# Latent attention in a fused block: four transfers of expert weights and the first splits take new places in the written-out orders

## The diff under test

The four written-out orders are replaced by others with the same stages. On ScalarE the first split stands behind the scores of pair 0 instead of behind heads 1, and the ten splits spread over the rest of the pairs; on GpSimd the first low part stands behind the first scaled probabilities instead of first. TensorE and VectorE have the same stages in a partly different sequence. In SyncE's queue quad 0 now stands behind the query weights of pair 3, quad 1 behind those of pair 5, quads 2 and 3 behind those of pair 7; the shared weights and quads 4 to 15 follow. Each quad is 768 KB, the query weights of one pair 448 KB, the shared weights 321 KB. No arithmetic changes and no bytes are added.

```diff
--- before.py
+++ after.py
@@ -145,36 +145,38 @@
 
 
 
-PE_LATENT = (("heads", 0), ("heads", 1), ("spread", 0), ("queries", 0), ("queries", 1), ("rest_queries", 0),
-             ("rest_queries", 1), ("heads", 2), ("fold", 13), ("heads", 3), ("fold", 14), ("queries", 2),
-             ("rest_reduced", 0), ("queries", 3), ("reduced", 0), ("rest_queries", 2), ("rest_queries", 3), ("heads", 4),
-             ("reduced", 1), ("scores", 0), ("queries", 4), ("rest_reduced", 1), ("heads", 5), ("rest_queries", 4),
-             ("scores", 1), ("reduced", 2), ("fold", 15), ("rest_reduced", 2), ("heads", 6), ("scores", 2), ("turned", 0),
-             ("rest_reduced", 3), ("queries", 5), ("rest_queries", 5), ("reduced", 3), ("values", 0), ("scores", 3),
-             ("output", 0), ("turned", 1), ("rest_reduced", 4), ("queries", 6), ("heads", 7), ("rest_queries", 6),
-             ("reduced", 4), ("values", 1), ("reduced", 5), ("scores", 4), ("rest_reduced", 5), ("turned", 2),
-             ("queries", 7), ("rest_queries", 7), ("values", 2), ("reduced", 6), ("scores", 5), ("rest_reduced", 6),
-             ("output", 1), ("turned", 3), ("output", 2), ("rest_reduced", 7), ("reduced", 7), ("scores", 6), ("turned", 4),
-             ("scores", 7), ("values", 3), ("turned", 5), ("output", 3), ("values", 4), ("turned", 6), ("values", 5),
-             ("output", 4), ("turned", 7), ("output", 5), ("values", 6), ("values", 7), ("output", 6), ("output", 7))
-ACT_LATENT = (("heads", 0), ("heads", 1), ("split", 0), ("split", 1), ("heads", 2), ("fold", 13), ("split", 2), ("split", 3),
-              ("heads", 3), ("fold", 14), ("split", 4), ("reduced", 0), ("split", 5), ("heads", 4), ("split", 6),
-              ("split", 7), ("scores", 0), ("reduced", 1), ("heads", 5), ("split", 8), ("split", 9), ("scores", 1),
-              ("reduced", 2), ("fold", 15), ("heads", 6), ("scores", 2), ("reduced", 3), ("values", 0), ("scores", 3),
-              ("heads", 7), ("reduced", 4), ("values", 1), ("reduced", 5), ("scores", 4), ("values", 2), ("reduced", 6),
-              ("scores", 5), ("reduced", 7), ("scores", 6), ("values", 3), ("scores", 7), ("values", 4), ("values", 5),
-              ("values", 6), ("values", 7))
-POOL_LATENT = (("low", 0), ("queries", 0), ("low", 1), ("queries", 1), ("low", 2), ("low", 3), ("queries", 2), ("low", 4),
-               ("scaled", 0), ("queries", 3), ("low", 5), ("scaled", 1), ("queries", 4), ("low", 6), ("scaled", 2),
-               ("queries", 5), ("scaled", 3), ("low", 7), ("queries", 6), ("low", 8), ("low", 9), ("scaled", 4),
-               ("scaled", 5), ("scaled", 6), ("scaled", 7))
+PE_LATENT = (("heads", 0), ("heads", 1), ("spread", 0), ("heads", 2), ("queries", 0), ("queries", 1), ("rest_queries", 0),
+             ("rest_queries", 1), ("fold", 13), ("heads", 3), ("fold", 14), ("queries", 2), ("rest_queries", 2),
+             ("reduced", 0), ("rest_reduced", 0), ("heads", 4), ("queries", 3), ("rest_reduced", 1), ("scores", 0),
+             ("rest_queries", 3), ("reduced", 1), ("queries", 4), ("heads", 5), ("reduced", 2), ("scores", 1),
+             ("rest_queries", 4), ("rest_reduced", 2), ("heads", 6), ("reduced", 3), ("fold", 15), ("scores", 2),
+             ("rest_reduced", 3), ("turned", 0), ("queries", 5), ("rest_queries", 5), ("values", 0), ("reduced", 4),
+             ("scores", 3), ("rest_reduced", 4), ("turned", 1), ("queries", 6), ("rest_queries", 6), ("heads", 7),
+             ("scores", 4), ("rest_reduced", 5), ("turned", 2), ("queries", 7), ("rest_queries", 7), ("reduced", 5),
+             ("values", 1), ("scores", 5), ("output", 0), ("output", 1), ("turned", 3), ("rest_reduced", 6), ("reduced", 6),
+             ("reduced", 7), ("values", 2), ("scores", 6), ("rest_reduced", 7), ("turned", 4), ("scores", 7), ("values", 3),
+             ("turned", 5), ("output", 2), ("values", 4), ("output", 3), ("turned", 6), ("output", 4), ("values", 5),
+             ("turned", 7), ("output", 5), ("values", 6), ("values", 7), ("output", 6), ("output", 7))
+ACT_LATENT = (("heads", 0), ("heads", 1), ("heads", 2), ("fold", 13), ("heads", 3), ("fold", 14), ("reduced", 0),
+              ("heads", 4), ("reduced", 1), ("scores", 0), ("split", 0), ("heads", 5), ("split", 1), ("split", 2),
+              ("reduced", 2), ("scores", 1), ("heads", 6), ("split", 3), ("fold", 15), ("split", 4), ("reduced", 3),
+              ("scores", 2), ("split", 5), ("values", 0), ("split", 6), ("split", 7), ("reduced", 4), ("scores", 3),
+              ("split", 8), ("split", 9), ("heads", 7), ("scores", 4), ("reduced", 5), ("values", 1), ("scores", 5),
+              ("reduced", 6), ("values", 2), ("reduced", 7), ("scores", 6), ("values", 3), ("scores", 7), ("values", 4),
+              ("values", 5), ("values", 6), ("values", 7))
+POOL_LATENT = (("queries", 0), ("queries", 1), ("queries", 2), ("queries", 3), ("scaled", 0), ("low", 0), ("queries", 4),
+               ("scaled", 1), ("low", 1), ("low", 2), ("scaled", 2), ("queries", 5), ("low", 3), ("scaled", 3),
+               ("queries", 6), ("scaled", 4), ("low", 4), ("low", 5), ("scaled", 5), ("low", 6), ("scaled", 6), ("low", 7),
+               ("scaled", 7), ("low", 8), ("low", 9))
 DVE_LATENT = (("queries", 0), ("queries", 1), ("queries", 2), ("scores", 0), ("queries", 3), ("sums", 0), ("scores", 1),
               ("queries", 4), ("sums", 1), ("scores", 2), ("turned", 0), ("queries", 5), ("sums", 2), ("scores", 3),
-              ("turned", 1), ("sums", 3), ("queries", 6), ("scores", 4), ("turned", 2), ("queries", 7), ("sums", 4),
+              ("turned", 1), ("queries", 6), ("sums", 3), ("scores", 4), ("turned", 2), ("sums", 4), ("queries", 7),
               ("scores", 5), ("turned", 3), ("sums", 5), ("scores", 6), ("turned", 4), ("scores", 7), ("sums", 6),
               ("turned", 5), ("sums", 7), ("turned", 6), ("turned", 7))
 
 FIRST_REDUCED = {p: min(("rest_reduced", "reduced"), key=lambda stage: PE_LATENT.index((stage, p))) for p in range(HP)}
+
+QUADS_BEHIND = ((), (), (), (0,), (), (1,), (), (2, 3))
 
 SPLIT_AT = {q - 1: q for q in range(AHEAD, QUADS)}
 
@@ -494,9 +496,11 @@
             sp.dma_start(c_sb[:, CONSTS_EARLY:], consts[:, CONSTS_EARLY:]).then_inc(c2_in, 16)
             for p in range(HP):
                 sp.dma_start(query_raw[:, p * QRW:(p + 1) * QRW], query_w[p]).then_inc(query_in[p], 16)
+                for q in QUADS_BEHIND[p]:
+                    sp.dma_start(quad(q), experts[q]).then_inc(e_in[q], 16)
             sp.dma_start(sh_sb[:], shared).then_inc(sh_in, 16)
             raw = range(OWN_QUADS, OWN_QUADS + RAW_QUADS)
-            for q in range(QUADS):
+            for q in range(OWN_QUADS, QUADS):
                 if q in raw:
 
                     sp.wait_ge(wq_ready, KD + 1)
```

## What the kernel has to compute

```python
# part 3: latent attention; DIM_Q, H, K, D_C, D_CQ, R = 256, 16, 128, 64, 192, 64
q_hk = (hidden_q @ Wq.T).reshape(Bv, Sv, H, K)
q_big = jnp.einsum('bshk,hkq->bshq', q_hk, w_kc_q)
q_big = _apply_rope(q_big, sin_q[None, :, None, :], cos_q[None, :, None, :])
kv_r = _apply_rope(kv_c, sin_k[None], cos_k[None])
q_r = jnp.einsum('bshq,hqr->bhsr', q_big, W_qr)
k_r = jnp.einsum('bld,hdr->bhlr', kv_r, W_kr)
scores = jnp.einsum('bhsr,bhlr->bhsl', q_r, k_r)
attn = jax.nn.softmax(scores, axis=-1)
ctx_c = jnp.einsum('bhsl,bld->bhsd', attn, kv_r)
ctx_lat = jnp.einsum('bhsd,hkd->bhsk', ctx_c, w_kc_kv)
return ctx_lat.transpose(0, 2, 1, 3).reshape(Bv, Sv, H * K) @ Wo.T

# part 4: every expert on every token, weighted by the top 8 of a softmax
def body(acc, xs):
    wgu, wd, w_e = xs
    g, u = jnp.split(jnp.dot(h, wgu.T), 2, axis=-1)
    eo = jnp.dot(jax.nn.silu(g) * u, wd.T)
    return (acc + eo * w_e[:, None], None)

# the whole
x = x + tanh(g_xattn[0]) * L0_xattn(layernorm(x), ctx_512)
x = x + tanh(g_ffn[0]) * L0_ffn(layernorm(x))
x = x + tanh(g_xattn[1]) * L1_xattn(layernorm(x), ctx_512)   # part 3
x = x + tanh(g_ffn[1]) * L1_ffn(layernorm(x))                # part 4
```

## Baseline

| | us |
|---|---|
| median of 3 runs | 135.12 (134.41 to 145.64) |
| profiled execution, its own time | 134.51 |
| its span (slowest core) | 132.7, cores 130.8 to 132.7 |
| PE busy | 117.7 (89%) |
| DVE busy | 84.0 (63%) |
| ACT busy | 77.5 (58%) |
| POOL busy | 54.1 (41%) |
| DMA queue of the large transfers | 24.89 MB, 59.1% of 16 engines' span |

### Its profile

The page is one execution under the profiler, slowest core; times in us unless marked ns, Lnnn a source line. Parts: engine busy times, 40 slices in busy tenths (PEclk is TensorE's granted clock), DMA queues, the critical chain, the costliest instruction groups (busy, mean ns, idle before and its releaser), DMA issues.

```text
span 132.7 us, 2615 instructions; the slowest of 8 cores (130.8 to 132.7 us)
## 1 busy us (share of the span) xinstructions
PE 117.7 (89%) x884; PEld 86.1 (65%) x884; DVE 84.0 (63%) x203; ACT 77.5 (58%) x191; POOL 54.1 (41%) x96
## 2 busy tenths in 40 slices
PE   6989899997989019999999969979999999999991
PEld 2345578644677019776786746758688888888880
DVE  0757978759837500378869966257559878878521
ACT  4257999969761056397444155239297677677230
POOL 5581989693330049878999835020000000000000
PEclk9999999999999965899999999999999999999999
DMA  3999999999999999999999995000000000000001
GB/s 111 147 310 294 316 328 311 359 309 310 329 318 338 311 350 356 330 331 274 281 307 346 348 325 200 4 0 2 5 2 0 0 0 5 0 0 0 0 0 40
DMA packets 6348, 25.21 MB, mean 190 GB/s; under 512 B 704, under 2 KB 1472, under 8 KB 6080
## 3 DMA queue, kind: packets, MB, share of 16 engines
q1 hardware_dynamic: 6048, 24.89, 59.1%
q10 hardware_dynamic: 288, 0.16, 0.4%
HBM read 24.92 MB, written 0.13 MB: 189 GB/s over the span
## 4 chain that ended last, share of the span: by engine, by line
PE 56%; SPq 19%; DMA 15%; DVE 4%; issue 2%; ACT 2%; ACTq 0%
PE pair_bank L1279 17%; DMA own_quads<-experts 15%; PE pair_bank L1304 10%; SPq L496 10%; SPq L483 5%; PE pair_bank L1127 4%; PE pair_bank L1197 3%; PE pair_bank L1144 3%; PE pair_bank L1224 3%; PE pair_bank L1209 3%; PE pair_bank L1293 3%; PE pair_bank L1233 2%; PE pair_bank L1172 2%; PE pair_bank L1151 2%; PE pair_bank L1179 1%
## 5 line engine op out<-in xcount | busy, mean ns | idle before, releaser
L1127 PE MATMUL pair_bank<-hT,query_raw 128*128 128x128 f32 x64 | 9.6, 300 | 6.6 <-ACT q_heads L801 6.0
L1127 PEld LDWEIGHTS pair_bank<-hT,query_raw 128*128 128x128 f32 x64 | 8.5, 208 | 7.6 <-issue 7.6
L1572 DVE TENSOR_TENSOR act_u<-silu,pair_bank 128x256 f32<-128x256 f32 x16 | 6.7, 421 | 8.9 <-ACT silu L854 8.1
L1507 DVE TENSOR_TENSOR own_cos<-pair_bank,c_sb 128x384 f32<-128x384 f32 x8 | 4.5, 558 | 12.3 <-PE pair_bank L1151 10.5
L793 ACT ACTIVATE probs_all<-pair_bank,lneg 128x256 f32<-128x256 f32 x16 | 7.5, 473 | 7.4 <-DVE lneg L1518 7.4
L854 ACT ACTIVATE silu<-pair_bank,rstd 128x256 f32<-128x256 f32 (+1 forms) x17 | 7.8, 467 | 6.8 <-PE pair_bank L1279 6.7
L946 PE MATMUL pair_bank<-filler 128*128 128x512 bf16 x25 | 8.6, 503 | 1.3 <-POOL filler L518 1.3
L640 POOL TENSOR_SCALAR probs_all<-probs_all,linv 128x256 f32<-128x256 f32 x16 | 7.5, 478 | 5.0 <-DVE linv L1524 5.0
L864 ACT COPY actT<-pair_bank 128x256 f32<-128x256 f32 x16 | 6.0, 376 | 4.5 <-PE pair_bank L1293 3.6
L423 POOL TENSOR_TENSOR own_low<-own_quads,w_high 128x256 fp32r<-128x256 f32 x12 | 8.4, 730 | 0.0
L720 ACT ACTIVATE probs_all<-masked,negmax 128x256 f32<-128x256 f32 x16 | 6.9, 499 | 1.9 <-DVE negmax L1379 1.7
(11 more groups left out here) (248 smaller groups left out, 327.8 us busy)
## 6 DMA issues: line engine op xcount, KB each, us to landing
fold_raw<-experts SPq DMA_DIRECT2D x6, 768.0 KB, 25.1
fold_raw<-fold_w SPq DMA_DIRECT2D x8, 512.0 KB, 16.9
query_raw<-query_w SPq DMA_DIRECT2D x8, 448.0 KB, 19.0
own_quads<-experts SPq DMA_DIRECT2D x4, 768.0 KB, 20.0
query_raw<-experts SPq DMA_DIRECT2D x4, 768.0 KB, 16.0
w_raw<-w SPq DMA_DIRECT2D x2, 1024.0 KB, 11.5
w_raw<-experts SPq DMA_DIRECT2D x2, 768.0 KB, 22.2
par<-params SPq DMA_DIRECT2D x1, 640.0 KB, 17.0
```

What stands on the lines that cost most here:

```text
L1127: last = nc.tensor.matmul(bank[heads_bank(p)][:, j * P:(j + 1) * P], wq[:, dk, j], hT[:, dk], start=(dk == 0), stop=(dk == KD - 1))
```

## Measured

Faster: a run takes 2.6% less time than it did.

The changed kernel takes 131.24 us (median of 4 runs, 130.88 to 131.63) against 134.87 us for the kernel before in the runs it is compared with. The ratio is 0.9743, with a 95% interval of 0.9694 to 0.9791: faster by 2.6%, some 3.5 us. The ratios leave out slow executions, such as the one of 145.64 us of the kernel before. The profiled execution took 131.63 us, its slowest core 129.8 us.

A forecast was written before the change was run, and what follows sets the result against it. TensorE was taken to set the pace, nearly always busy except for one hole: 8.5 us removed less 2 us of new waits is 6.5 us, 135.1 to 128.6 us, range 126.4 to 131.4 us.

The forecast's parts named there:

- 8.5 us removed: TensorE's path in latent attention: 5.98 us idle behind ScalarE's wait for quad 0, plus 2.55 us of slow clock.
- 2 us of new waits: Deduction from the 8.5 us for new waits in the filling and before the last pairs, leaving 6.5 us gained.
- 1 to 1.5 us of new waits expected while the pipeline fills: Filling, where reduced 0 now follows the rotation of pair 0 within a few microseconds: 1 to 1.5 us of new waits.
- nothing to do in the old hole: During TensorE's 5.98 us hole, GpSimd was said to have no work while VectorE finished two rotations.
- late query weights: Way to about 136 us: weights behind quads and GpSimd's low parts reopen 5 to 8 us holes; over 2% slower: 0.02.
- The forecast named both: First split behind pair 0's scores, so heads 2 and 3 await no transfer; quad 0 sent ahead of four query weights.
- the waits before the last pairs: Late pairs, GpSimd doing low parts between scaled probabilities, busy 5.66 of 6.0 us: 1 to 1.5 us of new waits.
- the clock to stay up: TensorE staying busy keeps its clock up, so the 5.1 us at 0.50 take about 2.55 us, saving 2.55 us.
- a queue that is late with its own results: GpSimd's low parts hold up roped queries and probabilities; with late query weights, TensorE holes of 5 to 8 us.

## Afterwards

### Why the prediction was wrong: a second hole, and the lower clock behind it

The forecast was 128.6 us, 6.5 us less than before, from 8.5 us removed and 2 us of new waits. The kernel came to 131.24 us and a gain of 2.6%, about 3.5 us: the direction was right, the size little more than half. Taken off the 135.1 us from which the forecast started, 2.6% gives 131.6 us, just above its range of 126.4 to 131.4 us. The cause is a new hole in TensorE's work before the last pairs of heads, made by one VectorE add that took 3.02 us beside GpSimd's work and takes 0.56 us without it.

**What was removed: right.** The forecast took 8.5 us off: 5.98 us of idle time and 2.55 us of slow clock. ScalarE had stood 7.44 us before its first split, until the transfer of quad 0 landed, TensorE had idled 5.98 us behind it, and then run 5.1 us at a granted clock of 0.50. After the change neither is there: TensorE is busy without a gap from 43.3 to 66 us at a clock of 1.00, and its eight matmuls of heads 3 take 1.16 us instead of 2.04. Those 8.5 us did go. The 1 to 1.5 us of new waits expected while the pipeline fills did not come at all: TensorE had none from 38.48 us to 66 us. The forecast read GpSimd as having had nothing to do in the old hole. It too had stood, 9.92 us, before its first low part, which needs the first split, with the first rotation add queued behind; that add now begins at 44.78 us instead of 49.78. The late query weights that the forecast named as the way to a worse time did not show either: from 38 to 90 us no wait in the changed kernel was for a transfer.

**What carries it: the orders, not the transfers.** The forecast named both. With the new orders and the transfers put back where they had been, the kernel took 131.04 us, ratio 0.9766 to the kernel before against 0.9743, with intervals that overlap. With the transfers moved alone it took 132.80 us, ratio 0.989, since the splits of quads 1 and 2 then waited 1.32 and 4.08 us for their transfers in front of the copies that TensorE needed. A split that starts at 50.8 us finds its quad landed in either order of the queue, as quad 0 had landed at 47.7 us before.

**The step that failed: the size of the waits before the last pairs.** The sum allowed 1 to 1.5 us there and took the clock to stay up. Measured on the slowest core were two waits of TensorE, 1.79 and 1.05 us, and the lower clock from about 70.7 to 77.5 us. That is 6.8 us at half speed, which costs 3.4 us. Together that is 6.2 us, or 5.2 us net of a wait of 1.04 us that the kernel before had had at that place and that the forecast did not count. The account of the slowest core closes: 5.98 + 2.55 + 1.04 us removed and 2.84 + 3.4 us added leave 3.3 us saved, and from the first heads to the router it measured 50.4 - 46.9 = 3.5 us.

**The main cause of the missing gain** is one VectorE instruction, the add that ends the rotation of pair 7, the only rotation add that VectorE does. It has two inputs in SBUF, and in every trace where it meets GpSimd's low parts, which are subtractions of two SBUF inputs, it ends only 0.4 us after them. The new order of GpSimd puts low parts 4 and 5, four instructions and 2.77 us without a pause, exactly where that add begins. So it took 3.02 us instead of 1.09 us before. TensorE waited for it, ScalarE's exponentials and the copy of the next reduced query stood behind the maxima that VectorE does after it, and TensorE waited for those in turn. With those two low parts moved one place back and nothing else changed, the add took 0.56 us, the clock was 1.00 throughout on all cores of the profiled execution, and the kernel took 126.40 us, ratio 0.9406 to the kernel before, against 0.9766 for a kernel with the same hole on the same chip. That is 4.8 us between the two by the ratios, and the 7.8 us gained on the kernel before are more than the 6.5 us of the forecast.

The forecast had looked for trouble at GpSimd, but as a queue that is late with its own results. In the changed kernel no wait of a matmul in this part was put down to GpSimd's results, and none of a weight load above 0.3 us; GpSimd did harm by what it kept another engine from doing. The kernel before held the sign of it. Its add of the same size had taken 1.09 us, twice the 0.56 us that it takes when GpSimd is idle, and had ended 0.41 us after GpSimd's low parts.

The page "SBUF — State Buffer" of the Trainium skill, in its section "SBUF: two separate sides", says that VectorE and GpSimd share one pair of SBUF ports as an exclusive lock, that a VectorE instruction with two SBUF inputs needs it against a GpSimd instruction that reads SBUF, and that whichever starts first has it for the whole instruction while the other "fully blocks". By that rule the add waits and the rotation multiplications, which read one input from PSUM, do not. The traces agree: in the kernel before, multiplications at 73.22 and 73.78 us took 0.55 and 0.56 us within a run of low parts, and the add behind them, at 74.38 us, took 1.09 us. They differ in one point: the add in the changed kernel, begun in the first of four GpSimd instructions, was held not for that one instruction of 0.7 us but to the end of all four.

Rivals: that VectorE's own order (rotation 7 ahead of the maxima of scores 5) makes the hole was tested by exchanging the two. The first wait stayed at 1.79 us and the add still ended 0.42 us after the low parts, though the kernel came to 128.52 us because the second wait went and the lower clock of the slowest core lasted 3.5 us instead of 6.8. So VectorE's order passes the delay on and lengthens it; it does not start it.

### What to carry to other kernels

When orders are rewritten, lay the GpSimd stages against the VectorE instructions that read two SBUF tensors, not only against their own consumers; one add on the critical path behind a run of GpSimd work gave back more than half of the gain here. Charge a hole in TensorE's work twice, once for the idle time and once for the lower clock that may come with it: here 2.84 us idle cost the slowest core 6.2 us. The second charge is uncertain, as the table below shows, but the slowest of 8 cores sets the time, so it seldom escapes. A wait for a transfer at the head of an engine's written-out order was here cured by the new orders, in which the waiting stage stands further back, and not by hurrying the transfer: with the transfers moved alone the next early stages waited for the next transfers.

### What the runs showed of the hardware

- An add on VectorE with two SBUF inputs (128x384, f32) took 0.56 us with GpSimd idle. Started 0.17 us into a run of four GpSimd instructions of about 0.7 us each, it did not get in between them but ended 0.42 us after the last, at 3.02 us. That held on all 8 cores. Started at two other points of such a run, 1.74 and 2.11 us into it, it took 1.45 and 1.09 us and ended 0.41 to 0.42 us after it too.
- Three rotation multiplications on VectorE with one input in PSUM, between 72.64 and 74.34 us of the kernel before, took 0.55 to 0.56 us each within such a run of GpSimd (72.27 to 75.06 us).
- A hole of 1.8 us was already enough to bring TensorE's lower clock (0.50 granted), but not on every core. All 8 cores of each profiled execution:

| kernel | waits of TensorE, us | lower clock, us |
|---|---|---|
| changed | 1.8, then 0.5 to 1.1 | 6.8 on six cores, 3.4 on two |
| changed, transfers put back | 1.8, then 0.5 to 1.1 | 6.8 on six cores, 3.4 on two |
| changed, maxima of scores 5 ahead of rotation 7 | 1.8 | 3.4 on six cores, none on two |
| changed, low parts 4 and 5 moved back | 0.6 and, 7 us later, 0.5 | none |
| before, first hole | 4.8 to 6.1 | 6.8 on six cores, 3.4 on two |
| before, wait at 75 to 77 us | 1.0 | none |
| before, transfers moved alone | 0.3 to 2.3, then up to 2.6 | 6.8 on two cores, 3.4 on five, none on one |

- On the slowest core of the changed kernel the clock fell as the second wait ended (70.7 us), but on cores 1 and 5 it had fallen before the second wait began, 0.2 and 0.8 us after the end of the first. So the second wait is not what brings it down everywhere; whether it is what made six cores stay low for 6.8 us is not shown.
